# A preln attention and experts block: the projection's result laid out in DRAM by head, kind and part instead of by kind and head

## The chip, the cores and the metric

The program runs on one core of one Trainium2 chip. The metric is the device time of one execution in microseconds. The kernel before was timed three times: 2131.0 us median, 2126.59 lowest, 2137.7 highest. One execution was also recorded by the hardware profiler; all rows below come from it.

## The reference

Eight sequences of 1024 tokens with 256 features go through one attention layer (16 heads of 16 features) and one layer of eight experts. Cut to what matters here:

```python
x = x + attention(layernorm(x), Wq, Wkv, Wout, bout)
x = x + experts(layernorm(x), gate_w, ln_w, ln_b, fc1s, b1s, fc2s, b2s)

def attention(x, Wq, Wkv, Wout, bout):              # x: (8, 1024, 256)
    q, kv = split(x @ Wq), split(x @ Wkv)           # (8 * 16 heads, 1024, 16)
    q, kv = rotary(q), rotary(kv)                   # keys and values are the same tensor
    att = einsum('bmd,bnd->bmn', q * 16 ** -0.5, kv)
    out = einsum('bij,bjd->bid', softmax(att), kv)
    return merge(out) @ Wout + bout
```

The experts each take the 1024 tokens that score highest for them, normalise them again, run two layers with a gelu between, and add the weighted result to the tokens' rows.

## The kernel before

The program is one sequence of stages. Each engine (TensorE, VectorE, ScalarE, GpSimd, and SyncE, which only issues DMAs) runs its own list of instructions in order, and semaphores tie the lists together. A DMA adds to its semaphore when it lands.

**Projection (`project`).** The eight sequences are cut into tiles of 128 tokens, 64 tiles in all, eight to a sequence. A tile is centred (ScalarE), turned (TensorE), multiplied with both weight matrices at once (TensorE), rotated (VectorE, GpSimd), and turned back so that features stand on partitions (TensorE, `ps_rT`). `back` on ScalarE writes the rounded upper part of the turned result to `parts[:, s, :, 0, ...]` and the untouched tokens-by-features copy to `values`; `low_part` on VectorE writes the rest, `parts[:, s, :, 1, ...]`. So every number of q and k is held as two parts, high and low (`CUTS = 2`). `steps` runs all of this with fixed lags: turned back is 10 steps behind, the low part 11.

The buffers `parts` and `values` hold two sequences (`SEQS = 2`), sequence number modulo two. When all eight tiles of a sequence are there, `store` on SyncE writes them to DRAM: for each of four blocks (q or k, heads 0 to 7 or 8 to 15) one DMA of 128 partitions by 8 KB, 1 MB each, and then one DMA of 1 MB of `values`. `back` may start on a sequence only when the sequence two before has been stored: at its first tile it waits for `parts_out[s]` and `v_out[s]` (lines 334 to 337). The same list of SyncE loads the input, four tiles (512 KB) at a time, between the stores: `load`, in the order that `body` in `sync` gives. The input's place comes free when the tile is centred.

**Attention (`attend`).** For each of 64 pairs of heads, SyncE loads (`load`, lines 500 to 521) a 128 KB block of values and, for each of the two heads, the rows of q and k. The product of two numbers in two parts is taken as three terms along the contraction: 48 rows of q against 48 rows of k, high with high, low with high, high with low. In the kernel before, the rows of q for a head are 32 rows in which high and low of one feature follow each other, then 16 rows of high; of k, the 16 high rows each written twice in a row (a DMA whose source has a step of 0), then 16 low rows. Three buffers turn round, so a pair's rows are loaded two pairs ahead. The first three pairs are loaded by `load_first`, which SyncE issues between the stores of the sixth and of the seventh sequence. TensorE computes scores twice for each pair: first for the row maxima (`sm`, reduced by VectorE at line 764), later, with two more rows that carry the maxima, for the exponentials (`st`, read by ScalarE at line 851). The first pair's maxima are taken as soon as the projection has left its banks (`banks_free`), and its turned maxima are written by ScalarE's queue (`first_max_rows`). On SyncE, the attention begins with `stored`, which waits for all stores.

After each pair, SyncE moves the attended block, its denominators and the scaled result through DRAM: `fetch` (lines 600 to 609), `fetch_rden`, `put_on` (lines 619 to 624). The last of these views its 32 source partitions as 16 rows by two:

```python
sp.dma_start(on_dram[one(q.n), h * DH:(h + 1) * DH].rearrange("o r (c x) -> (o c) r x", c=HALVES),
             on[h * ROWS // 2:(h + 1) * ROWS // 2, q.buf]).then_inc(on_out[q.buf], 16)
```

**The rest.** Output projection, residual, second normalisation and gate (`finish`), choice of the tokens (`choose`), and the experts. The change doesn't touch them.

Of the kernel before, what the change touches and what calls it, by code (L numbers as in the profile page):

```python
# [16 lines left out]
F32 = mybir.dt.float32  # L17
# [8 lines left out]
P = 128  # L26
B, N, D = 8, 1024, 256
H, DH = 16, 16
# [71 lines left out]
def project(nc, ctx, own, x, w_qkv, rot_cos, rot_sin, ident_d, parts_dram, v_dram):  # L100
# [64 lines left out]
    def sync(sp, load_first):  # L165
        def load(it, g):
            if past(it):

                sp.wait_ge(xc_done, it * STEP + ((g + 1) * GROUP - STEP))
            sp.dma_start(xb[:, g * GROUP:(g + 1) * GROUP],  # L170
                         x_v[bass.ds(it * GROUPS + g, 1)].rearrange("o p i d -> p (o i) d")).then_inc(x_in[g], 16)

        def store(it, s):

            done = it * STEP + (s + 1) * TILES
            sp.wait_ge(high_done, done)
            sp.wait_ge(low_done, done)
            for c in range(4):
                kind, chunk = c // 2, c % 2
                sp.dma_start(  # L180
                    parts_dram[kind, bass.ds((it * SEQS + s) * H + chunk * 8, 8)].rearrange("h d u n -> (h d) (u n)"),
                    parts[:, s, c].bitcast(F32).rearrange("p u n -> p (u n)")).then_inc(parts_out[s], 16)
            sp.wait_ge(values_done, done)
            sp.dma_start(v_dram[:, bass.ds((it * SEQS + s) * PAIRS, PAIRS)].rearrange("p r n -> p (r n)"),
                         values[:, s].rearrange("p r i h e -> p (r i h e)")).then_inc(v_out[s], 16)

        def body(it):

            load(it + 1, 0)
            if past(it):  # L190
                store(it - 1, 1)
            load(it + 1, 1)
            load(it + 1, 2)
            store(it, 0)
            load(it + 1, 3)

        load(0, 0)
        sp.dma_start(w[:], w_qkv.rearrange("(c p) n -> p c n", p=P)).then_inc(consts_in, 16)
        sp.dma_start(ident[:], ident_d).then_inc(consts_in, 16)
        sp.dma_start(cosb[:], rot_cos).then_inc(consts_in, 16)  # L200
        sp.dma_start(sinb[:], rot_sin).then_inc(consts_in, 16)
        for g in range(1, GROUPS):
            load(0, g)
        for it in range(PASSES - 1):
            body(it)
        store(PASSES - 2, 1)
        sp.wait_ge(parts_out[0], 16 * 4)
        sp.wait_ge(v_out[0], 16)
        load_first(sp)
        for s in range(SEQS):  # L210
            store(PASSES - 1, s)

    def stored(sp):

        for s in range(SEQS):
            sp.wait_ge(parts_out[s], 16 * 4 * PASSES)
            sp.wait_ge(v_out[s], 16 * PASSES)

    def banks_free(pe):
# [96 lines left out]
    def scalar(act):  # L316
        def centre(it, k, n):
            act.wait_ge(mv_done, n - n % GROUP + GROUP)
            if past(n, 2):

                act.wait_ge(xT_done, n - 1)
            nc.scalar.activation(xc[:, k % 2], xb[:, k], ACT.Identity, bias=mv[:, k, 0:1], scale=-1.0
                                 ).then_inc(xc_done, 1)

        def turned_tokens(it, k, n):
            act.wait_ge(xT_done, n + 1)
            if past(n, 2):

                act.wait_ge(q_done, n - 1)
            nc.scalar.copy(xcT[:, k % 2], ps_xT[:, k % 2, 0:DC]).then_inc(xcT_done, 1)  # L330

        def back(it, k, n):
            s, i = k // TILES, k % TILES
            if i == 0 and past(it):

                act.wait_ge(parts_out[s], 16 * 4 * it)
                act.wait_ge(v_out[s], 16 * it)
            act.wait_ge(rT_done, n + 1)
            nc.scalar.copy(parts[:, s, :, 0, i * P:(i + 1) * P], ps_rT[:, k % 2]).then_inc(high_done, 1)
            nc.scalar.copy(values[:, s, :, i],  # L340
                           rot[:, k % 2, D:2 * D].rearrange("p (r h d) -> p r h d", h=2, d=DH)
                           ).then_inc(values_done, 1)

        def body(j):
            for stage, lag in ((centre, CENTRE), (turned_tokens, TURN), (back, BACK)):
                n = tile(j, lag)
                if n:
                    stage(*n)

        steps(body, BACK)  # L350
# [42 lines left out]

HEAD_ROWS = 64
DATA_ROWS = 3 * DH
QK_RUNS = 2


def attend(nc, ctx, own, parts_dram, v_dram, max_dram, o_dram, rden_dram, on_dram):
# [58 lines left out]
    drained = a.sem("a_drained")  # L458
    pv_done = a.sem("a_pv_done")
    evac_done = a.sem("a_evac_done")  # L460
    QK_LOADS = 2 * 2 * QK_RUNS

    class Pair:

# [37 lines left out]
    def load(sp, q):  # L502
        if not (q.p is not None and q.p < 3):

            sp.wait_ge(filled, (q.n - 2) * FILLS)
            sp.wait_ge(v_placed, q.n - 2)
        sp.dma_start(v_raw[:, q.buf].rearrange("p i h e -> p (i h e)"),
                     v_dram[:, bass.ds(q.n, 1)].rearrange("p o n -> p (o n)")).then_inc(v_in[q.buf], 16)
        for h in range(2):
            both = slice(HEAD_ROWS * h, HEAD_ROWS * h + CUTS * DH)  # L510
            third = slice(both.stop, both.stop + DH)
            q_parts, k_parts = [parts_dram[kind, bass.ds(q.n * 2 + h, 1)] for kind in range(2)]
            sp.dma_start(qb[both, q.buf, :].bitcast(F32),
                         q_parts.rearrange("o d u n -> (o d u) n")).then_inc(qk_in[q.buf], 16)
            sp.dma_start(qb[third, q.buf, :].bitcast(F32),
                         q_parts[:, :, 0].rearrange("o d n -> (o d) n")).then_inc(qk_in[q.buf], 16)
            sp.dma_start(kb[both, q.buf, :].bitcast(F32),
                         k_parts[:, :, 0].rearrange("o d n -> (o d) n").unsqueeze(1).to_broadcast([DH, CUTS, N])
                         ).then_inc(qk_in[q.buf], 16)
            sp.dma_start(kb[third, q.buf, :].bitcast(F32),  # L520
                         k_parts[:, :, 1].rearrange("o d n -> (o d) n")).then_inc(qk_in[q.buf], 16)

    def first_max_rows(eng):
        q = Pair(0, 0, 0)
# [1329 lines left out]
def project_attend_finish(nc, stores, later, t, parts, values, maxima, o, rden, on, table, out, gate):  # L1854


    with ExitStack() as ctx:
        with ExitStack() as own:
            (second, load_pairs, set_buffers, attended, banks_left, invert_second, invert_last, scale_second, scale_last,
             settle_second, settle_last) = attend(nc, ctx, own, parts, values, maxima, o, rden,  # L1860
                                                  on)
        early = Early(nc, ctx)
        with ExitStack() as own:
            first, stored, banks_free = project(nc, ctx, own, t["x"], t["w_qkv"], t["rot_cos"], t["rot_sin"], t["ident"],
                                                parts, values)
        third, load_next, finished = finish(nc, ctx, ctx, early, stores, t["x"], on, table, out, gate)
        block = ctx.enter_context(nc.Block())

        @block.sync
        def _(sp):  # L1870
            def load_finish(sp, s):
                load_next(sp, attended, s)

            def load_constants(sp, k):
                if k == 0:
                    early.load(sp, t["w_out"], t["w_gate"])
                else:
                    later.load(sp, t, k - 1)

            early.load_bias(sp, t["b_out"], t["ident"])  # L1880
            first.sync(sp, load_pairs)
            second.sync(sp, stored, load_finish, load_constants)
            third.sync(sp, attended, settle_second, settle_last)

        @block.tensor
        def _(pe):
            first.tensor(pe)
            second.tensor(pe, banks_free)
            third.tensor(pe, banks_left)

        @block.vector
        def _(dve):
            early.split_bias(dve)
            first.vector(dve)
            second.vector(dve)
            third.vector(dve, {4: invert_second, 8: invert_last})

        @block.scalar
        def _(act):
            first.scalar(act)  # L1900
            second.scalar(act)
            third.scalar(act)

        @block.gpsimd
        def _(pool):
            set_buffers(pool)
            first.gpsimd(pool)
            second.gpsimd(pool)
            third.gpsimd(pool, {8: scale_second, 12: scale_last})
# [3 lines left out]

def block_kernel(nc, t, out):

    parts = nc.dram_tensor("qkv_parts", (2, B * H, DH, CUTS, N), F32).ap()
    values = nc.dram_tensor("values", (P, B * PAIRS, TILES * 2 * DH), F32).ap()
    maxima = nc.dram_tensor("turned_maxima", (NP, P, 32), F32).ap()
    o = nc.dram_tensor("attended", (NP, 2, HALVES, 2 * DH, CHUNK), F32).ap()
    rden = nc.dram_tensor("reciprocal_denominators", (NP, P, 2 * N // P), F32).ap()  # L1920
# [73 lines left out]
```

## Time and profile before

| | |
|---|---|
| median of three runs | 2131.0 us |
| the profiled execution, device time | 2131.0 us |
| its span in the profile | 2129.2 us |
| TensorE busy, VectorE busy | 93%, 89% of the span |
| the projection | from the start to about 174 us |
| the attention | about 174 to 1490 us |
| DMA, mean over the span | 106 GB/s |
| DMA in slices 2 to 4 (53 to 213 us) | 309, 302, 230 GB/s |

The device time holds the span and 1.8 us around it. "Idle before" in a row of the trace is the time for which the engine stood still just before that instruction, with what ended it. The DMA share is a mean over 16 DMA engines: 1.00 means that all 16 were moving data all the time, and a value slightly over 1 comes from packets that overlap.

### The profile page before, as it was taken

To read this page: it belongs to the slowest core of one execution; us is meant where nothing else is said; L and a number is where in the kernel's file an instruction comes from. 1 tells how busy PE (TensorE), PEld (TensorE's weight loads), DVE (VectorE), ACT (ScalarE), POOL (GpSimd) and SP (SyncE) were. 2 spreads that over 40 slices of the span, in tenths; PEclk is the share of its full clock that TensorE was granted. 3 is DMA by queue.
4 is the path that set the end of the run, shared out by engine and by line. 5 is a ranking of instruction groups with operands and counts; after the bars stand their busy time and mean duration, and the time that the engine had idled before them with its cause. 6 is when DMAs were issued, how large, how long until landed. Compare 5 with 4: busy or idle time off the path is not lost. (4 is left out here: it accounts for less than half of the span.)

```text
span 2129.2 us, 52718 instructions
## 1 busy us (share of the span) xinstructions
PE 1976.5 (93%) x16620; PEld 1029.0 (48%) x16620; DVE 1888.5 (89%) x3093; ACT 1472.5 (69%) x2778; POOL 560.9 (26%) x767
## 2 busy tenths in 40 slices
PE   7997999999999999999999999999896159999998
PEld 4553333333333333333333333333585148999997
DVE  8998899999999999999999999998487788888863
ACT  4662788888888888888888888888543034444443
POOL 5661010101101101011011011111484016555653
PEclk9996899999999999999999999999997569999999
DMA  4886232222222222222222222223493024434332
GB/s 175 309 302 230 57 90 77 86 73 82 86 69 88 79 76 85 74 82 86 69 88 81 75 86 74 80 86 118 139 333 135 17 89 95 92 83 107 85 68 28
DMA packets 156363, 225.60 MB, mean 106 GB/s; under 512 B 52115, under 2 KB 111862, under 8 KB 151158
## 3 DMA queue, kind: packets, MB, share of 16 engines
q1 hardware_dynamic: 135526, 198.86, 29.5%
q0 software_dynamic: 12288, 17.05, 4.8%
q10 hardware_dynamic: 8464, 8.67, 1.2%
q8 instruction: 40, 0.66, 0.1%
q14 instruction: 45, 0.37, 0.1%
HBM read 130.35 MB, written 94.09 MB: 105 GB/s over the span
## 5 line engine op out<-in xcount | busy, mean ns | idle before, releaser
L764 DVE TENSOR_REDUCE a_mx<-a_sm 128x2 f32<-128x1024 f32 x1024 | 1233.8, 1221 | 45.9 <-PE a_sm L717 29.7
L851 ACT ACTIVATE a_prob<-a_st 128x512 f32<-128x512 f32 x2048 | 1112.7, 597 | 198.6 <-PE a_st L686 164.7
L717 PE MATMUL a_sm<-a_k,a_q 48*128 48x512 f32 x2048 | 758.3, 459 | 10.0 <-DVE a_mx L764 8.4
L686 PE MATMUL a_st<-a_q,a_k 50*128 50x512 f32 x2048 | 759.6, 452 | 1.7 <-DMA a_q<-a_mrow 1.7
L704 PE MATMUL a_pv<-a_prob,a_v 128*32 128x256 f32 x8192 | 658.9, 394 | 23.5 <-ACT a_oraw L858 20.5
L686 PEld LDWEIGHTS a_st<-a_q,a_k 50*128 50x128 f32 x2048 | 308.0, 186 | 427.8 <-ACT a_prob L851 419.7
L704 PEld LDWEIGHTS a_pv<-a_prob,a_v 128*32 128x32 f32 x8192 | 162.1, 108 | 408.3 <-ACT a_prob L851 212.6
L717 PEld LDWEIGHTS a_sm<-a_k,a_q 48*128 48x128 f32 x2048 | 301.4, 189 | 22.1 <-DVE a_mx L764 20.1
L1766 ACT ACTIVATE e_hT<-e_ps_h,e_b1b 128x512 f32<-128x512 f32 x128 | 88.2, 689 | 207.1 <-PE e_ps_h L1803 197.1
L826 POOL TENSOR_TENSOR a_v<-a_v_raw,a_zero 128x256 f32<-128x256 f32 x64 | 39.6, 621 | 672.0 <-PE a_pv L704 672.0
L1803 PE MATMUL e_ps_o<-e_w_high,e_hT_high 128*128 128x256 f32 x512 | 146.0, 285 | 0.0
L1803 PE MATMUL e_ps_o<-e_w_high,e_hT_low 128*128 128x256 f32 x512 | 144.9, 283 | 0.4 <-issue 0.4
L1803 PE MATMUL e_ps_o<-e_w_low,e_hT_high 128*128 128x256 f32 x512 | 144.8, 283 | 0.0
L816 POOL TENSOR_TENSOR a_nsplit<-a_nm,a_zero 128x16 fp32r<-128x16 f32 x64 | 14.4, 226 | 488.9 <-DVE a_nm L772 488.9
L1656 DVE TENSOR_TENSOR e_hT_low<-e_hT,e_hT_high 128x512 fp32r<-128x512 f32 x128 | 86.4, 689 | 45.3 <-ACT e_hT_high L1772 35.8
L367 PE MATMUL p_ps_q<-p_w,p_xcT 128*128 128x512 f32 x256 | 122.9, 603 | 1.7
L1719 POOL TENSOR_TENSOR e_ahead<-l_row_no 128x1 f32<-128x1 f32 x72 | 49.4, 686 | 248.4 <-DVE e_idx L1612 158.5
L1742 POOL DMA_INDIRECT out_dram<-e_ob,e_idx x64 | 110.9, 1732 | 13.8 <-issue 8.7
L1803 PE MATMUL e_ps_h<-e_yT_high,e_w_high 128*128 128x512 f32 x256 | 101.9, 398 | 0.0
L1803 PE MATMUL e_ps_h<-e_yT_low,e_w_high 128*128 128x512 f32 x256 | 101.0, 395 | 0.0
L1803 PE MATMUL e_ps_h<-e_yT_high,e_w_low 128*128 128x512 f32 x256 | 100.6, 393 | 0.0
L1803 PEld LDWEIGHTS e_ps_o<-e_w_high,e_hT_low 128*128 128x128 f32 x512 | 98.1, 192 | 0.6 <-issue 0.6
(142 smaller groups left out, 2165.8 us busy)
## 6 DMA issues: line engine op xcount, KB each, us to landing
qkv_parts<-p_parts SPq DMA_DIRECT2D x32, 1024.0 KB, 8.2
a_q<-qkv_parts SPq DMA_DIRECT2D x128, 128.0 KB, 2.5
a_k<-qkv_parts SPq DMA_DIRECT2D x128, 128.0 KB, 2.9
attended<-a_oraw SPq DMA_DIRECT2D x64, 256.0 KB, 2.1
e_w<-in_fc_dram SPq DMA_DIRECT2D x16, 1024.0 KB, 5.5
token_table<-f_tab ACTq DMA_DIRECT2D x8, 1056.0 KB, 7.2
p_x<-in_x_dram SPq DMA_DIRECT2D x16, 512.0 KB, 5.7
values<-p_values SPq DMA_DIRECT2D x8, 1024.0 KB, 12.3
```

The costliest lines, as they stand in the source:

```text
L367: mm = nc.tensor.matmul(ps_q[:, k % 2], xcT[:, k % 2, c], w[:, c], start=(c == 0), stop=(c == DC - 1))
L686: nc.tensor.matmul(st[:, slot % RING], kb[rows, q.buf, jt * P:(jt + 1) * P], qb[rows, q.buf, ic * CHUNK:(ic + 1) * CHUNK], start=True, sto ...
L704: mm = nc.tensor.matmul(pv[row:row + 2 * DH, cols], vb[:, q.buf, jt, h, :], prob[:, jt % 2, h, start:start + QUARTER], start=(jt == 0 and ...
L717: mm = nc.tensor.matmul(sm[:, slot, h], qb[rows, q.buf, qt * P:(qt + 1) * P], kb[rows, q.buf, kc * CHUNK:(kc + 1) * CHUNK], start=True, st ...
L764: nc.vector.tensor_reduce(mx[:, qt, kc, :], sm[:, slot], AX.X, ALU.max, negate=True).then_inc(max_done, 1)
L826: nc.gpsimd.tensor_tensor(vb[:, q.buf, :, :, 0:DH], v_raw[:, q.buf], zero[:].unsqueeze(3).to_broadcast([P, TILES, 2, DH]), ALU.add).then_i ...
L851: nc.scalar.activation(prob[:, jt % 2, h, ic * CHUNK:(ic + 1) * CHUNK], st[:, slot % RING], ACT.Exp, scale=DH ** -0.5).then_inc(drained, 1)
L1656: nc.vector.tensor_tensor(group_of(hT_low, g), hT[:, g % 4], group_of(hT_high, g), ALU.subtract).then_inc(hT_low_done, 1)
L1719: nc.gpsimd.tensor_tensor(ahead[:], row_no[:], row_no[:], ALU.add).then_inc(ahead_done, 1)
L1742: nc.gpsimd.indirect_dma_start(out=out_rows, out_offset=bass.IndirectOffsetOnAxis(ap=idx[:, k, i:i + 1], axis=0), in_=ob[:, i], in_offset= ...
L1766: nc.scalar.activation(hT[:, g % 4], ps_h[:, g % 3], ACT.Gelu_apprx_tanh, bias=b1b[:, k, g % FC:g % FC + 1]).then_inc(gelu_done, 1)
L1803: return nc.tensor.matmul(to, weights, moving, start=first, stop=last)
```

## The change

The DRAM tensor of q and k was ordered (kind, head, feature, part, token). It is now ordered (head, kind, part, feature, token). The tensor of values was ordered (partition, pair, numbers of the pair); it is now (sequence, pair, partition, numbers). Nothing in the chip's own memories moves, except that the rows of q and k of a head now stand part after part: q as 16 high, 16 low, 16 high, k as 16 high, 16 high, 16 low. The three terms of the product are the same, in another order.

What it does to the DMAs:

- A store of 128 partitions by 8 KB becomes two, one for each part, of 128 partitions by 4 KB. A block of eight heads is no longer one piece of DRAM: each head's 16 rows are, 64 KB, and the next head's stand 256 KB further. There are eight such stores for a sequence in place of four, and 64 in place of 32 in all.
- The store of the values writes eight pieces of 1 KB from each partition in place of one piece of 8 KB.
- The loads of q and k stay eight for a pair, of 32 or 16 rows of 4 KB; each now reads one piece of DRAM. The load of the values reads one piece of 128 KB, where it read 128 pieces of 1 KB 64 KB apart.
- The waits count the larger number of stores.

```diff
@@ project, sync: store
             for c in range(4):
                 kind, chunk = c // 2, c % 2
-                sp.dma_start(
-                    parts_dram[kind, bass.ds((it * SEQS + s) * H + chunk * 8, 8)].rearrange("h d u n -> (h d) (u n)"),
-                    parts[:, s, c].bitcast(F32).rearrange("p u n -> p (u n)")).then_inc(parts_out[s], 16)
+                for part in range(CUTS):
+                    sp.dma_start(
+                        parts_dram[bass.ds((it * SEQS + s) * H + chunk * 8, 8), kind, part],
+                        parts[:, s, c, part].bitcast(F32)).then_inc(parts_out[s], 16)
             sp.wait_ge(values_done, done)
-            sp.dma_start(v_dram[:, bass.ds((it * SEQS + s) * PAIRS, PAIRS)].rearrange("p r n -> p (r n)"),
-                         values[:, s].rearrange("p r i h e -> p (r i h e)")).then_inc(v_out[s], 16)
+            sp.dma_start(v_dram[bass.ds(it * SEQS + s, 1)].rearrange("o r p n -> p (o r) n"),
+                         values[:, s].rearrange("p r i h e -> p r (i h e)")).then_inc(v_out[s], 16)
@@ project, sync
-        sp.wait_ge(parts_out[0], 16 * 4)
+        sp.wait_ge(parts_out[0], 16 * 4 * CUTS)
@@ project, stored
-            sp.wait_ge(parts_out[s], 16 * 4 * PASSES)
+            sp.wait_ge(parts_out[s], 16 * 4 * CUTS * PASSES)
@@ project, scalar: back
-                act.wait_ge(parts_out[s], 16 * 4 * it)
+                act.wait_ge(parts_out[s], 16 * 4 * CUTS * it)
@@ attend
-QK_RUNS = 2
+Q_RUNS = ((0, 0, 2), (2 * DH, 0, 1))
+K_RUNS = ((0, 0, 1), (DH, 0, 2))
-    QK_LOADS = 2 * 2 * QK_RUNS
+    QK_LOADS = 2 * (len(Q_RUNS) + len(K_RUNS))
@@ attend: load
-                     v_dram[:, bass.ds(q.n, 1)].rearrange("p o n -> p (o n)")).then_inc(v_in[q.buf], 16)
+                     v_dram[bass.ds(q.n, 1)].rearrange("o p n -> (o p) n")).then_inc(v_in[q.buf], 16)
         for h in range(2):
-            both = slice(HEAD_ROWS * h, HEAD_ROWS * h + CUTS * DH)
-            third = slice(both.stop, both.stop + DH)
-            q_parts, k_parts = [parts_dram[kind, bass.ds(q.n * 2 + h, 1)] for kind in range(2)]
-            sp.dma_start(qb[both, q.buf, :].bitcast(F32),
-                         q_parts.rearrange("o d u n -> (o d u) n")).then_inc(qk_in[q.buf], 16)
-            sp.dma_start(qb[third, q.buf, :].bitcast(F32),
-                         q_parts[:, :, 0].rearrange("o d n -> (o d) n")).then_inc(qk_in[q.buf], 16)
-            sp.dma_start(kb[both, q.buf, :].bitcast(F32),
-                         k_parts[:, :, 0].rearrange("o d n -> (o d) n").unsqueeze(1).to_broadcast([DH, CUTS, N])
-                         ).then_inc(qk_in[q.buf], 16)
-            sp.dma_start(kb[third, q.buf, :].bitcast(F32),
-                         k_parts[:, :, 1].rearrange("o d n -> (o d) n")).then_inc(qk_in[q.buf], 16)
+            for kind, (buf, runs) in enumerate(((qb, Q_RUNS), (kb, K_RUNS))):
+                for row, part, parts in runs:
+                    row += HEAD_ROWS * h
+                    sp.dma_start(buf[row:row + parts * DH, q.buf, :].bitcast(F32),
+                                 parts_dram[bass.ds(q.n * 2 + h, 1), kind, part:part + parts]
+                                 .rearrange("o s d n -> (o s d) n")).then_inc(qk_in[q.buf], 16)
@@ block_kernel
-    parts = nc.dram_tensor("qkv_parts", (2, B * H, DH, CUTS, N), F32).ap()
-    values = nc.dram_tensor("values", (P, B * PAIRS, TILES * 2 * DH), F32).ap()
+    parts = nc.dram_tensor("qkv_parts", (B * H, 2, CUTS, DH, N), F32).ap()
+    values = nc.dram_tensor("values", (B, PAIRS, P, TILES * 2 * DH), F32).ap()
```

SyncE's list in the projection, where the first and the second sequence are stored; `-` is the kernel before, `+` the changed one, and the numbers are the shape of a DMA's destination, `x4` four such DMAs:

```order
-L180 DMA qkv_parts<-p_parts 128x2048 x4
-L184 DMA values<-p_values 128x2048
+L181 DMA qkv_parts<-p_parts 8x16x1024 x8
+L185 DMA values<-p_values 128x8x256
 L170 DMA p_x<-in_x_dram 128x4x256 x2
```

The places of the stores among the loads of the input stay. The outermost size of the stores' destination goes from 128 to 8. In the attention, this piece of SyncE's list holds a pair's loads and the small transfers of earlier pairs; first the kernel before:

```order
L507 DMA a_v_raw<-values 128x256
L513 DMA a_q<-qkv_parts 32x1024
L515 DMA a_q<-qkv_parts 16x1024
L517 DMA a_k<-qkv_parts 32x1x1024
L520 DMA a_k<-qkv_parts 16x1024
```

and the changed kernel at the same place, for the first of the pair's heads, with the scaled result's DMA (`put_on`) that both have a few rows on:

```order
L509 DMA a_v_raw<-values 128x256
L515 DMA a_q<-qkv_parts 32x1024
L515 DMA a_q<-qkv_parts 16x1024
L515 DMA a_k<-qkv_parts 16x1024
L515 DMA a_k<-qkv_parts 32x1024
L619 DMA attended_normalised<-a_on 2x16x512 x2
```

The number and the sizes of a pair's loads stay; of k, the short one now comes ahead of the long one.

## Rows read from the trace of the kernel before

**Rows 1.** Page, part 1 and 2: busy time, and 40 slices of 53.2 us.

```profile
PE 1976.5 (93%) x16620; PEld 1029.0 (48%) x16620; DVE 1888.5 (89%) x3093; ACT 1472.5 (69%) x2778; POOL 560.9 (26%) x767
DMA  4886232222222222222222222223493024434332
```

**Rows 2.** Windows of the projection: busy us and count by engine, clock, DMA share, GB/s.

```profile
40.00:60.00 20.00, 19.73 (x84) 11.28 (x83) 19.91 (x52) 12.47 (x32) 12.74 (x13) 1.00 0.83 315
60.00:80.00 20.00, 19.73 (x85) 11.28 (x84) 19.91 (x51) 12.47 (x32) 12.64 (x13) 1.00 0.84 316
```

**Rows 3.** Timeline of SyncE's DMA issues in the projection: start, us, what.

```profile
40.93 3.10 SPq L180 DMA_DIRECT2D qkv_parts<-p_parts  x4
60.65 3.12 SPq L180 DMA_DIRECT2D qkv_parts<-p_parts  x4
80.38 3.09 SPq L180 DMA_DIRECT2D qkv_parts<-p_parts  x4
139.58 3.69 SPq L180 DMA_DIRECT2D qkv_parts<-p_parts  x4
```

**Rows 4.** Windows: all engines on stores, first sequence and the last two.

```profile
43.00:52.00 9.00, 8.87 (x35) 4.93 (x35) 8.96 (x24) 6.08 (x16) 5.41 (x5) 1.00 1.02 420
172.00:190.00 18.00, 11.63 (x32) 4.45 (x31) 16.08 (x15) 1.18 (x3) 1.44 (x3) 0.50 1.01 427
```

**Rows 5.** Windows in the attention: `attended_normalised` alone, then `a_num` alone.

```profile
302.70:303.85 1.15, 1.15 (x16) 0.37 (x12) 1.15 (x1) 1.07 (x3) 0.00 (x0) 1.00 0.13 50
311.00:311.80 0.80, 0.80 (x14) 0.17 (x10) 0.79 (x2) 0.72 (x3) 0.00 (x0) 1.00 0.26 102
```

**Rows 6.** Timeline of SyncE's issues around those two windows.

```profile
300.61 1.61 SPq L623 DMA_DIRECT2D attended_normalised<-a_on  x2
302.43 0.64 SPq L617 DMA_DIRECT2D a_rrep<-reciprocal_denominators  x1
...
308.46 0.55 SPq L608 DMA_DIRECT2D a_num<-attended  x1
309.20 1.57 SPq L542 DMA_DIRECT2D a_q<-turned_maxima  x2
```

**Rows 7.** Window of the first loads of the input, pieces of 1 KB.

```profile
8.00:12.00 4.00, 1.53 (x5) 1.12 (x6) 3.68 (x19) 1.78 (x5) 1.63 (x4) 1.00 0.93 297
```

**Rows 8.** Timeline of ScalarE: `back` at the first and last tile of sequence 8.

```profile
158.95 0.59 ACT L339 CAST p_parts<-p_ps_rT 128x512 fp32r<-128x512 f32 x1 [0.89 <-PE p_ps_rT L376]
...
172.91 0.58 ACT L339 CAST p_parts<-p_ps_rT 128x512 fp32r<-128x512 f32 x1 [0.63 <-PE p_ps_rT L376]
```

**Rows 9.** Windows at the projection's end: TensorE's clock.

```profile
168.00:171.00 3.00, 1.03 (x9) 0.72 (x8) 2.76 (x6) 1.78 (x4) 2.11 (x3) 1.00 1.02 197
171.40:174.50 3.10, 1.14 (x6) 0.77 (x6) 1.38 (x2) 1.78 (x4) 2.04 (x4) 0.50 1.03 427
```

**Rows 10.** Timeline of TensorE at its first matmuls, before the clock's first record.

```profile
10.43 1.09 PE L358 MATMUL p_ps_xT<-p_ident,p_xc 128*128 128x128 f32 x4 [10.43 <-ACT p_xc L322]
11.56 3.37 PE L367 MATMUL p_ps_q<-p_w,p_xcT 128*128 128x512 f32 x4
14.76 0.38 PE L358 MATMUL p_ps_xT<-p_ident,p_xc 128*128 128x128 f32 x2
```

**Rows 11.** Waits of SyncE's list up to 240 us: for whom, total, times, longest.

```profile
SPq L534 <- DVE a_mrow L782: 24.4, 1, 24.4
```

**Rows 12.** Waits of SyncE's list, 240 to 1450 us.

```profile
SPq L535 <- DVE a_mrow L782: 255.5, 60, 8.0
SPq L507 <- PE a_st L686: 163.8, 60, 3.0
```

**Rows 13.** Windows: the first pairs' loads of 16 and 32 rows; steady attention.

```profile
165.00:170.00 5.00, 3.77 (x18) 2.00 (x16) 4.52 (x10) 2.67 (x6) 3.01 (x3) 1.00 1.08 173
260.00:280.00 20.00, 19.65 (x192) 7.30 (x192) 19.44 (x20) 17.50 (x34) 2.31 (x4) 1.00 0.29 84
```

**Rows 14.** Page, part 6: DMA issues, KB each, median us from issue to landing.

```profile
a_q<-qkv_parts SPq DMA_DIRECT2D x128, 128.0 KB, 2.5
a_k<-qkv_parts SPq DMA_DIRECT2D x128, 128.0 KB, 2.9
turned_maxima<-a_mrow SPq DMA_DIRECT2D x63, 16.0 KB, 1.4
```

More of the change, by code:

```diff
@@ L1859, in project_attend_finish @@
             (second, load_pairs, set_buffers, attended, banks_left, invert_second, invert_last, scale_second, scale_last,
-             settle_second, settle_last) = attend(nc, ctx, own, parts, values, maxima, o, rden,
+             settle_second, settle_last) = attend(nc, ctx, own, parts, values.rearrange("b r p n -> (b r) p n"), maxima, o, rden,
                                                   on)
```

## The prediction

> **What bounds the kernel now.** I read the page's busy shares first [rows 1]: TensorE stands at 93% and VectorE at 89%, so a change that moves only DMAs must first make a DMA late before it costs anything. Then the DMA digits of the same page: 8, 8 and 6 in slices 2 to 4, which are the projection, then 2 nearly everywhere. The projection is where the DMA engines are near their limit. Windows of 20 us there [rows 2] show TensorE busy 19.73 and VectorE 19.91 of 20 us, and beside them a DMA share of 0.83 to 0.84. So the projection is bound by VectorE and TensorE, and the DMAs fit under it with a sixth to spare. The pace is in the issue times of the stores [rows 3]: 40.93, 60.65, 80.38, and the sixth at 139.58, so 19.73 us for a sequence of eight tiles. The attention (share 0.29 in [rows 13]) has DMA time in plenty: the digits there are 19.65 of 20 us for TensorE and 19.44 for VectorE.
>
> **The stores of q and k: how many DMA engines take part.** This step decides the case. In [rows 4] stores of 128 partitions by one piece each run at a share of 1.01 to 1.02 and 420 to 427 GB/s, so all 16 engines move, 26 GB/s each. The changed stores have a destination of 8 x 16 x 1024. The trace of before holds two DMAs of that kind. `put_on` writes 32 partitions to a destination of 2 x 16 x 512; two of them were issued from 300.61 [rows 6], and while they alone move data the share is 0.13 at 50 GB/s [rows 5]. 0.13 of 16 is two engines, at 25 GB/s each. `fetch` reads `a_num` from a source whose outermost size is 4 (2 heads by 2 halves) into 64 partitions: share 0.26 and 102 GB/s [rows 5], which is four engines at 25.5. In both, the number of engines is the outermost size of the side that has fewer. By that, a store with 8 outermost runs on eight engines, at half of 420 to 427 GB/s, which is 210 to 213.
>
> The Trainium skill, page "DMA: Bandwidth & Descriptors", section "Why a DMA increments its semaphore by 16 and not by 1", says that a DMA uses the largest number up to 16 that divides the slowest size that isn't 1 of both sides. By that rule the stores would use 8, the time forecast below; by the partition count alone they would use 16, the first rival. The two windows of two and four engines agree with the page.
>
> **A sequence's DMA time on the eight busy engines.** The others idle meanwhile, since a DMA's engines take their pieces in order and the stores follow each other.
>
> - Parts: 4 blocks x 1.049 MB = 4.19 MB at 210 GB/s = 20.0 us (bounds: 19.6 at 213; 21.8 if mixed traffic costs some 9% as an estimate from 0.83 x 19.73 = 16.4 us of share in a sequence, where the bytes at 420 GB/s need 15.0).
> - Values: 1.05 MB on 16 engines, now in pieces of 1 KB. The input's loads have pieces of that size: 297 GB/s at share 0.93 [rows 7], 319 GB/s when full, so 3.3 us, where the 8 KB pieces took 2.5.
> - Input: 0.52 MB a load, 1.6 us each at the same rate, two for a sequence.
>
> Together 20.0 + 3.3 + 3.2 = 26.5 us, against a pace of 19.73. It no longer fits.
>
> **Who waits.** `back` at the first tile of a sequence waits for the store two sequences before. ScalarE then stands, with centring for TensorE queued behind, so TensorE and VectorE stand too one tile later. Follow the DMAs: the first store is issued at 40.93; data arrive 1.4 us after issue (the landing time of a 16 KB DMA, [rows 14]), so the engines start at 42.3. From there they never run dry until the sixth store is done: it is ready at most 20 us after `back` is let go, while the fifth takes 23.3 or more. That makes six stores of 23.3 = 139.8, and between them nine loads of the input (two after each of the first four stores, one after the fifth) at 1.6 = 14.4. The sixth store lands at 42.3 + 139.8 + 14.4 = 196.5. `back` of the eighth sequence waits for it. In the trace before, it starts at 158.95 [rows 8]. The delay is 37.5 us. The first stall is at the third sequence (store 1 lands at about 65.6, `back` asks near 60), the later ones are 6 to 7 us each; the sum of stalls is the same 37.5.
>
> The input's loads queue behind the stores as well. The load after the fourth store feeds a tile that is wanted just after `back` has been released by that same store, so it is late by 0 to 2 us; I take 0.5.
>
> **What comes after.** From 158.95 the rest of the projection took 15 us before. TensorE's granted clock fell to 0.5 at 171.4 after some idle time (1.03 busy of 3 us, [rows 9]), the lower of its levels 1.2 and 2.4 GHz, so stalls of 6 us with TensorE idle will bring it down too. At the kernel's start [rows 10], TensorE took 4.3 us for two tiles without turning back at the lower rate, 2.2 us a tile, before the rows turn fast at 14.76: 4 us of full work brought the clock up. With turning back that is an estimated 3.3 us a tile at the lower clock against 2.47. Within the stalls' period it is hidden (8 x 3.3 = 26.4, no more than 26.5); after the last stall it costs about 2 us, bounds 0 and 6.
>
> The seventh and eighth stores and the nine loads of each of the first three pairs follow on the same engines. The loads, issued ahead of the seventh store, are there by about 204, before the projection ends at 174.2 + 39 = 213. Seventh and eighth end near 204 + 46.6 = 251. `stored` lets SyncE go then; it was let go at 197 and then waited 24.4 us for the second pair's maxima [rows 11], which come 39 us later now, near 261. So 10 us of cover is left and it costs nothing; without it each us counts. The first maxima's eight small DMAs on ScalarE's queue, however, now share two engines with a running store. TensorE waits for them; I take 1.5 us (0 to 6).
>
> **The loads in the attention.** SyncE's own waits [rows 12] are 255.5 us for VectorE and 163.8 for TensorE, so neither its time nor a landing of 2.5 to 2.9 us [rows 14], two pairs ahead of use, is on the path. One contiguous read may be shorter; gain 0, bounds 0 and -2 over all pairs. If that cover were gone, 0.3 us on 64 pairs would be some 20 us, but a pair's 0.92 MB need 5.3 us at the 173 GB/s of [rows 13], out of about 20.
>
> **Sum.** 37.5 + 0.5 + 2 + 1.5 = 41.5 on 2131.0 (the profiled execution's own time, span 2129.2 and 1.8 around it, equal to the median). 2172.
>
> **The rivals.**
>
> - *No change, since the stores still use 16 engines.* The source does have 128 partitions in its outermost size, as the stores before. Then a sequence needs 10.0 + 3.3 + 3.2 = 16.5 us under 19.73, all hidden: 2131, not slower. Against it: `put_on`, also with its partitions on the source side, got two engines.
> - *The stores run slower than eight engines can.* Each of the eight reads 16 neighbouring partitions in order, and 64 KB that stand 256 KB apart are written together. In [rows 13], loads into 16 or 32 partitions keep all engines busy (1.08) at only 173 GB/s, so how partitions are spread can cost a factor of 2.4. If pairs of engines hinder each other by half, parts need 40 us, and the sixth store lands at 42.3 + 6 x 43.3 + 14.4 = 316: delay 157, 2290. Half of that effect gives 2230. Against it: the four engines into 64 partitions went at 25.5 GB/s each [rows 5]. The Trainium skill, "SBUF — State Buffer", section "Door 1: The DMA port swizzle", puts partitions 32 apart on one port, by which the first and the third of the eight engines would share one while in step, and this rival's time would come out; the row of four engines, of which two pairs stood 32 apart, doesn't bear it out.
> - *Faster through the loads*, if contiguous reads help where I see no wait. It needs the stores to cost nothing as well, and the bound of 2 us gives 2129; a gain above 0.5% would need more than any row shows.
>
> **Chances.** Eight engines, 2172, own range 2160 to 2192: 0.76. No change: 0.11. Slower than eight: 0.10. Something faster: 0.03. A measurement of this kernel can tell 0.5%, about 10.7 us. Slower by more than that: 0.86; within: 0.11; faster: 0.03. The range, from the edge of no change to halfway into the second rival: 2138 to 2225.
>
> **What would show it.** In the profile after: a DMA share of about 0.5 to 0.6 in the projection with some 210 to 250 GB/s, stores issued some 26 us apart rather than 19.7, ScalarE's line `back` waiting for DMA `values` or `qkv_parts` in six stalls that sum to 37 us, and the attention's windows unchanged. A share near 0.84 and a pace of 19.7 would prove the first rival; a store rate near 107 GB/s the second. Wrong would also be a stall of SyncE's `stored` past the second pair's maxima.

## The result and the profile after

The changed kernel takes 2191.5 us (median of 4 runs, 2186.7 to 2195.3), the kernel before 2130.4. The ratio is 1.030, with a 95% interval from 1.027 to 1.034: slower by 61 us. Forecast were 2172 and a range of 2138 to 2225. The direction and the main mechanism were as forecast; the size was 61 us where 41.5 were expected, half as much again. The profiled execution of the changed kernel took 2197.4 us with a span of 2195.6, so its trace has 66.4 us more than that of before.

The page of the changed kernel, parts 1, 2 and 6 (the last: bytes of one DMA, and the median time to landing where the trace has one), to be laid beside [rows 1, 14]:

```profile
PE 1989.7 (91%) x16620; PEld 1034.6 (47%) x16620; DVE 1892.5 (86%) x3093; ACT 1471.8 (67%) x2778; POOL 562.9 (26%) x767
DMA  3667623233323323322332332333486033343432
qkv_parts<-p_parts SPq DMA_DIRECT2D x64, 512.0 KB
a_q<-qkv_parts SPq DMA_DIRECT2D x128, 128.0 KB, 2.8
a_k<-qkv_parts SPq DMA_DIRECT2D x128, 128.0 KB, 2.9
```

VectorE and TensorE run the same instructions (busy 1892.5 and 1989.7 us against 1888.5 and 1976.5) in a longer span. The DMA digits of the projection are spread over one slice more and are lower, 6, 6, 7, 6, where they were 8, 8, 6. So the projection got longer while its DMAs were less busy on average. The loads of q and k land no sooner than before.

Windows of the changed kernel: stores of q and k at the first and the third sequence, then the steady attention (busy us and count by engine, clock, DMA share, GB/s):

```profile
49.00:55.00 6.00, 5.86 (x23) 3.16 (x23) 5.96 (x18) 4.37 (x12) 3.97 (x5) 1.00 0.51 209
101.00:110.00 9.00, 9.00 (x31) 5.06 (x30) 7.58 (x20) 3.94 (x11) 4.78 (x4) 0.79 0.53 212
340.00:360.00 20.00, 19.65 (x194) 7.30 (x192) 19.44 (x20) 17.50 (x34) 2.05 (x5) 1.00 0.37 92
```

Against [rows 4] the share is 0.51 in place of 1.02 and the rate 209 GB/s in place of 420. That is eight engines, each as fast as before. In the attention TensorE and VectorE are busy 19.65 and 19.44 us of 20, exactly as in [rows 13].

ScalarE's line `back` (now line 340), at the first tile of the third to the eighth sequence; the bracket holds the idle time before it and what ended that:

```profile
71.69 0.58 ACT L340 CAST p_parts<-p_ps_rT 128x512 fp32r<-128x512 f32 x1 [11.47 <-DMA values<-p_values]
98.40 0.58 ACT L340 CAST p_parts<-p_ps_rT 128x512 fp32r<-128x512 f32 x1 [6.92 <-DMA values<-p_values]
125.62 0.58 ACT L340 CAST p_parts<-p_ps_rT 128x512 fp32r<-128x512 f32 x1 [7.34 <-DMA values<-p_values]
152.98 0.58 ACT L340 CAST p_parts<-p_ps_rT 128x512 fp32r<-128x512 f32 x1 [7.43 <-DMA values<-p_values]
183.43 0.59 ACT L340 CAST p_parts<-p_ps_rT 128x512 fp32r<-128x512 f32 x1 [10.56 <-DMA values<-p_values]
208.65 0.58 ACT L340 CAST p_parts<-p_ps_rT 128x512 fp32r<-128x512 f32 x1 [5.19 <-DMA values<-p_values]
```

The six idle times sum to 48.9 us. The eighth sequence is let go at 208.65, against 158.95 in [rows 8]: 49.7 us late.

The waits of the changed kernel up to 300 us (for whom, us in total, times, longest), and the issue of the first pair's maxima rows on ScalarE's queue with the first matmul of the scores for the exponentials, which waited for them:

```profile
ACT p_parts L340 <- DMA values<-p_values: 48.9, 6, 11.5
PE a_st L682 <- DMA a_q<-a_mrow: 14.4, 1, 14.4
DVE p_stats L233 <- DMA p_x<-in_x_dram: 1.6, 3, 0.8
```
```profile
246.58 11.50 ACTq L527 DMA_DIRECT2D a_q<-a_mrow  x8
266.29 0.76 PE L682 MATMUL a_st<-a_q,a_k 50*128 50x512 f32 x1 [14.39 <-DMA a_q<-a_mrow]
```

The kernel before issued these rows at:

```profile
196.25 5.84 ACTq L531 DMA_DIRECT2D a_q<-a_mrow  x8
```

and TensorE waited 1.7 us for them. So these scores start at 266.3 in place of 203.3, 63 us later, of which 12.7 come from this second wait (14.4 less 1.7) and the rest from the projection. After that, the attention takes 1304.9 us against 1303.9, and everything behind it 624.4 against 622.0. Sum: 63.0 + 1.0 + 2.4 = 66.4.

### The profile page after: what moved, and what is told of

The parts are those of the page before. It is cut to its first block and busy times, and to the rows that moved or that the text cites. A ratio compares the mean times of both kernels' runs of the same rounds, so it can differ in the third digit from the quotient of the medians.

```text
span 2195.6 us, 52636 instructions
## 1 busy us (share of the span) xinstructions
PE 1989.7 (91%) x16620; PEld 1034.6 (47%) x16620; DVE 1892.5 (86%) x3093; ACT 1471.8 (67%) x2778; POOL 562.9 (26%) x767
## 5 line engine op out<-in xcount | busy, mean ns | idle before, releaser
L682 PE MATMUL a_st<-a_q,a_k 50*128 50x512 f32 x2048 | 759.4, 452 | 15.5 <-DMA a_q<-a_mrow 14.4
L1762 ACT ACTIVATE e_hT<-e_ps_h,e_b1b 128x512 f32<-128x512 f32 x128 | 88.2, 689 | 210.3 <-PE e_ps_h L1799 196.5
L812 POOL TENSOR_TENSOR a_nsplit<-a_nm,a_zero 128x16 fp32r<-128x16 f32 x64 | 14.4, 226 | 501.6 <-DVE a_nm L768 501.6
L368 PE MATMUL p_ps_q<-p_w,p_xcT 128*128 128x512 f32 x256 | 133.2, 646 | 0.3
L340 ACT CAST p_parts<-p_ps_rT 128x512 fp32r<-128x512 f32 x64 | 37.5, 586 | 108.5 <-PE p_ps_rT L377 59.5
L303 POOL TENSOR_TENSOR p_rot<-p_tcos,p_tsin 128x512 f32<-128x512 f32 x64 | 81.4, 1273 | 111.1 <-ACT p_values L341 93.9
```

What stands on the lines that cost most here:

```text
L303: nc.gpsimd.tensor_tensor(rot[:, k % 2], t_cos[:, k % 2], t_sin[:, k % 2], ALU.add).then_inc(rot_done, 1)
L368: mm = nc.tensor.matmul(ps_q[:, k % 2], xcT[:, k % 2, c], w[:, c], start=(c == 0), stop=(c == DC - 1))
L682: nc.tensor.matmul(st[:, slot % RING], kb[rows, q.buf, jt * P:(jt + 1) * P], qb[rows, q.buf, ic * CHUNK:(ic + 1) * CHUNK], start=True, sto ...
L1762: nc.scalar.activation(hT[:, g % 4], ps_h[:, g % 3], ACT.Gelu_apprx_tanh, bias=b1b[:, k, g % FC:g % FC + 1]).then_inc(gelu_done, 1)
```

## The experiments

**How many engines, against how many and how small stores.** Two kernels are each other's mirror. The first keeps everything of the kernel before, and only puts an unused row behind each head's 16, so that heads don't join in DRAM (the edit is cut; the loads leave the unused row out as well):

```diff
-    parts = nc.dram_tensor("qkv_parts", (2, B * H, DH, CUTS, N), F32).ap()
+    parts = nc.dram_tensor("qkv_parts", (2, B * H, DH + 1, CUTS, N), F32).ap()
-                    parts_dram[kind, bass.ds(..., 8)].rearrange("h d u n -> (h d) (u n)"),
+                    parts_dram[kind, bass.ds(..., 8), 0:DH].rearrange("h d u n -> h d (u n)"),
```

> The kernel before with its own order of q and k in DRAM, its four stores of 8 KB pieces for a sequence and its own loads. One thing is changed: each head's 16 rows in DRAM are followed by one unused row, so a store's destination is 8 x 16 x 2048 instead of 128 x 2048. Theory (the number of DMA engines is the outermost size, here 8): DMA share near 0.5 while parts are stored, a pace of 26 to 27 us for a sequence, ScalarE waits for the stores some 45 us in all, and about 14 us for the first maxima rows: 2180 to 2195. Rival 1 (more and smaller DMAs are what costs, since the changed kernel has eight stores of 4 KB pieces): as before, 2131. Rival 2 (heads 256 KB apart in DRAM cost): heads are 136 KB apart here, so most of the loss goes: 2131 to 2150.

Measured: 2192.9 us (2187.8 to 2195.3), ratio 1.028 (1.020 to 1.036). Its two waits that answer to those above, from the waits up to 420 us:

```profile
ACT p_parts L340 <- DMA values<-p_values: 45.2, 6, 11.3
PE a_st L687 <- DMA a_q<-a_mrow: 16.0, 1, 16.0
```

This is the changed kernel's loss, in full and in the same two waits, with four stores of 8 KB pieces and the old loads. Neither the number and size of the stores nor the distance of 256 KB (here it is 136) nor the new order of rows is needed for it.

The second has the changed kernel's eight stores of 4 KB pieces, in a layout in which each is one run of DRAM (cut: the loads follow the layout, and the waits count eight stores):

```diff
-    parts = nc.dram_tensor("qkv_parts", (2, B * H, DH, CUTS, N), F32).ap()
+    parts = nc.dram_tensor("qkv_parts", (2, CUTS, B * H, DH, N), F32).ap()
+                for part in range(CUTS):
+                    sp.dma_start(
+                        parts_dram[kind, part, bass.ds(..., 8)].rearrange("h d n -> (h d) n"),
+                        parts[:, s, c, part].bitcast(F32)).then_inc(parts_out[s], 16)
```

> The changed kernel's number and size of stores (eight for a sequence, 4 KB pieces) in a layout (kind, part, head, feature, token), so that each store is one run of 512 KB and its destination is 128 x 1024. The loads keep the order of rows of the kernel before (q as 16 x 2 rows), the values keep the layout before. Theory: 16 engines, everything hidden, 2131 (within 0.3%). Rival 1 (number and piece size of the stores cost): 2150 to 2190. This and the padded kernel are each other's mirror.

Measured: 2128.7 us (median of 10 runs), ratio 0.998 (0.995 to 1.001), no change. A window of it with stores at work, and its wait for the maxima rows:

```profile
43.00:49.00 6.00, 5.87 (x25) 3.29 (x24) 6.00 (x14) 4.00 (x11) 3.58 (x4) 1.00 1.02 406
```
```profile
PE a_st L687 <- DMA a_q<-a_mrow: 1.7, 1, 1.7
```

The share is back at 1.02. ScalarE's `back` waits for no DMA in this trace. The padded kernel differs from the kernel before in nothing but the unused row, and so in the outermost size of the stores' destination; the joined one has the number and the piece size of the changed kernel's stores. So it is this size that separates 2129 from 2193.

**Does the number follow the size?** One unused row behind each two heads gives a destination of 4 x 32 x 2048 (in the edit above, groups of two heads in place of one).

> As the kernel with one unused row behind each head, but one unused row behind each two heads, so that a store's destination is 4 x 32 x 2048. Theory: four engines at 25.5 to 26.5 GB/s each, parts of a sequence need 40 us, values and input some 3 to 6 beside them, so a pace of 43 to 46 us; the sixth store lands near 42 + 6 x 44 = 306 instead of before 159, and the last two stores (another 86 us) end after the second pair's maxima are wanted, so the sync list becomes late as well by 20 to 40 us: 2280 to 2340. Rival (only whether the rows join counts, not how many outermost groups there are): about as the kernel with 8 groups.

Measured: 2314.8 us, a single run. A window of stores, and the waits up to 420 us:

```profile
49.00:55.00 6.00, 5.87 (x23) 3.15 (x22) 5.96 (x18) 4.34 (x12) 4.11 (x5) 1.00 0.25 102
```
```profile
ACT p_parts L340 <- DMA values<-p_values: 156.5, 6, 30.4
PE a_st L687 <- DMA a_q<-a_mrow: 21.2, 1, 21.2
PE a_st L687 <- DMA a_q<-turned_maxima: 9.1, 1, 9.1
```

A share of 0.25 at 102 GB/s is four engines at 25.5 GB/s. Outermost 128, 8 and 4 thus give 16, 8 and 4 engines. The third wait is the new one that was expected when the last stores outlast the second pair's maxima; it is 9.1 us, where SyncE was expected to be late by 20 to 40. The rival, that only the joining of rows counts, expected the time of the kernel with eight groups, 2193, and falls.

**The values.** First the changed kernel with the values back in their old order (cut: the load and the tensor go back with it):

```diff
-            sp.dma_start(v_dram[bass.ds(it * SEQS + s, 1)].rearrange("o r p n -> p (o r) n"),
-                         values[:, s].rearrange("p r i h e -> p r (i h e)")).then_inc(v_out[s], 16)
+            sp.dma_start(v_dram[:, bass.ds((it * SEQS + s) * PAIRS, PAIRS)].rearrange("p r n -> p (r n)"),
+                         values[:, s].rearrange("p r i h e -> p (r i h e)")).then_inc(v_out[s], 16)
```

> The changed kernel with the values in the order before (stores of 8 KB pieces, loads of 1 KB rows 64 KB apart); q and k as in the changed kernel. Theory: each sequence's store is shorter by 0.8 us of transfer on the eight busy engines (3.3 against 2.5), so the sixth lands 5 us earlier: 2185 to 2189. Rival (pieces of 1 KB of values, which all 16 engines carry while eight are behind, upset the order and are behind the 10 us that the forecast of the sixth store's landing missed): 2175 to 2182.

Measured: 2189.6 us (2182.0 to 2191.3), ratio 1.025 (1.017 to 1.033). The profiled execution waits 52.7 us at `back` and 11.3 us for the maxima rows, 64.0 together against 63.3 in the changed kernel: the first term did not shrink. The rival, that the small pieces cost 10 us or more, falls. The theory had 2185 to 2189; its 5 us are within the scatter of the runs and neither shown nor excluded.

Then the kernel before with the values alone in the new order (the same lines the other way round, with q and k as before):

> The kernel before with the values alone in the changed layout (stores of 1 KB pieces, loads from one run of 128 KB); q and k as before. Theory: the store's destination is 128 x 8 x 256, so it stays on 16 engines, costs under 1 us more for a sequence beneath a pace of 19.7 with a sixth of DMA time free, and the loads are waited for by nobody: same as before within 0.3%. Rival (the values' layout has a cost or a gain of its own, in the first pairs' loads or in the attention): over 5 us either way.

Measured: 2126.8 us (median of 10), ratio 1.000 (0.997 to 1.003). Where all 16 engines store, the values' layout has no cost and no gain: a window from 40 to 60 us has VectorE at 19.91 us of 20 as in [rows 2], with a DMA share of 0.86 in place of 0.83.

**The wait for the first maxima rows.** In the changed kernel, the stores of the last two sequences are held until these rows have landed (cut: the wait's way from one stage to the other):

```diff
+    def hold_stores(sp):
+        sp.wait_ge(first_m_in, 16 * 2 * BLOCKS)
@@ project, sync
         load_first(sp)
+        hold(sp)
         for s in range(SEQS):
             store(PASSES - 1, s)
```

> The changed kernel, but the sync list issues the stores of the last two sequences only when the first pair's maxima rows have landed in the rows of q. Theory (the wait of 14.4 us for these rows comes from their eight small DMAs sharing two of the eight busy engines with the stores): that wait falls to the 1.7 us of the kernel before and the rows need about 7 us from first issue to last landing, as before; in return the two stores start near 253 instead of 219 and 246, take about 48 us, and end near 301, some 15 to 20 us after the second pair's maxima are there, so TensorE has a new wait for the turned maxima of the second pair. In sum 2185 to 2205. Rival (the rows' DMAs are slow for another cause, such as the lower clock or the issue on ScalarE's own queue): the wait stays at 10 us or more while no store runs.

Measured: 2226.3 us (2222.7 to 2234.7), ratio 1.046 (1.041 to 1.051), above the 2185 to 2205 expected. Its eight issues of maxima rows, two of its waits up to 420 us, and the stores on SyncE with the transfer of the second pair's maxima that now follows them:

```profile
249.72 5.83 ACTq L528 DMA_DIRECT2D a_q<-a_mrow  x8
```
```profile
PE a_st L686 <- DMA a_q<-turned_maxima: 38.1, 1, 38.1
PE a_st L686 <- DMA a_q<-a_mrow: 1.7, 1, 1.7
```
```profile
256.62 12.02 SPq L181 DMA_DIRECT2D qkv_parts<-p_parts  x8
268.68 1.41 SPq L185 DMA_DIRECT2D values<-p_values  x1
270.19 28.37 SPq L181 DMA_DIRECT2D qkv_parts<-p_parts  x8
298.60 2.18 SPq L185 DMA_DIRECT2D values<-p_values  x1
318.54 0.36 SPq L532 DMA_DIRECT2D turned_maxima<-a_mrow  x1
```

The question it was made for is answered: with no store beside them, the eight DMAs are issued in 5.83 us and TensorE waits 1.7 us, both as before, though TensorE's clock is at the same lower level. So the stores made them slow. My miss is in the other half. The two held stores need from 256.6 to 318.5, which is 62 us where I had put 48, and TensorE waits 38.1 us for what stands behind them. Two windows show where it went:

```profile
286.00:294.00 8.00, 0.00 (x0) 0.00 (x0) 0.00 (x0) 0.00 (x0) 0.00 (x0) 0.69 0.49 139
310.00:319.00 9.00, 0.00 (x0) 0.00 (x0) 0.00 (x0) 0.00 (x0) 0.00 (x0) 0.50 0.19 65
```

The second of the stores starts with 8 us at 139 GB/s although eight engines are busy, and at the end a share of 0.19 over 9 us says that most of the eight are done and the last are still at work. Neither was in the 48 us, as neither was in the forecast. What the whole kernel lost beyond these waits (2226 against 2191) is not split up.

**Where the stores' time beyond 23.3 us goes.** Windows of the changed kernel, of the one with an unused row behind each head, and of the one with four engines, over the first microseconds of the first store:

```profile
44.00:46.00 2.00, 2.00 (x6) 0.99 (x7) 2.00 (x5) 1.24 (x4) 2.00 (x2) 1.00 0.49 86
46.00:48.00 2.00, 2.00 (x10) 1.16 (x9) 2.00 (x5) 1.56 (x4) 0.66 (x2) 1.00 0.49 156
48.00:50.00 2.00, 2.00 (x10) 1.23 (x9) 2.00 (x5) 1.20 (x4) 0.90 (x2) 1.00 0.50 203
```
```profile
44.00:46.00 2.00, 1.87 (x10) 1.09 (x9) 2.00 (x6) 1.19 (x4) 1.92 (x3) 1.00 0.45 98
46.00:48.00 2.00, 2.00 (x10) 1.18 (x9) 2.00 (x6) 0.82 (x3) 1.41 (x2) 1.00 0.47 123
48.00:50.00 2.00, 2.00 (x10) 1.10 (x9) 2.00 (x6) 1.24 (x4) 1.26 (x1) 1.00 0.50 172
```
```profile
44.00:46.00 2.00, 2.00 (x8) 0.99 (x9) 2.00 (x6) 1.10 (x4) 2.00 (x2) 1.00 0.24 57
```

The share is 0.45 to 0.50 from the first microseconds: eight engines are busy. But they move 86 to 98 GB/s, less than half of what the same eight move a little later. Four engines start the same way, at 57 GB/s where 98 to 102 follow. The stores with 16 engines don't start so (406 GB/s over 43 to 49 us above). Against 209 GB/s, the three windows of the changed kernel lack the bytes of 1.7 us.

The slow start is not the first store's alone, and it can last longer. Windows of the changed kernel at the start of the sixth store and in the eighth:

```profile
179.00:181.00 2.00, 0.00 (x0) 0.00 (x0) 0.00 (x0) 0.00 (x0) 0.00 (x0) 0.73 0.53 105
250.00:254.00 4.00, 1.56 (x4) 0.54 (x4) 3.31 (x3) 0.00 (x0) 0.00 (x0) 0.50 0.48 144
```

In the eighth store the rate stays at 127 to 149 GB/s from 246 to 258, and the maxima rows' small DMAs, which run in that time, are not needed for it: in `hold` they were done before, and the last store started as slowly.

This is the second rival in part: engines that are busy and move at about half their rate, at a store's start and not all through it. What holds them there (a way into the chip's memory, or the DRAM) was not tried and stays open. The Trainium skill, "SBUF — State Buffer", section "Door 1: The DMA port swizzle", would have the first and third engine on one port while in step, which fits a rate that starts at half and recovers. The four-engine load of [rows 5], whose engines stood in the same relation, ran at full rate, and no run here moves the partitions apart to show it.

## Why the prediction was right, and where it was too small

**Number of engines: right.** Two engines for a size of 2 and four for 4 in the trace of before led to eight for 8. The share of 0.51 at 209 GB/s, where 210 were forecast, and the kernels with 16 and 4 engines show it. The Trainium skill, "DMA: Bandwidth & Descriptors", section "Why a DMA increments its semaphore by 16 and not by 1", gives the largest number up to 16 that divides the slowest size, other than 1, of both sides, and the sizes 2, 4, 8 and 128 seen here all agree with it.

**The store's time: the mis-sized term.** The sum had 23.3 us for each store of a sequence, six of them in a row, and no start-up. The sixth landed at 208.6 instead of 196.5. 6 of these 12 us were lost at the first store already (71.7 against 65.6). The intervals after it were 26.7, 27.2, 27.4, 30.5 and 25.2 against 26.5, four times, and 24.9.

That four of these five lie within 1 us of the forecast is partly luck. The trace's record of single pieces, read store by store, has the pieces of q and k of the first six stores at work for 25.4, 23.9, 24.3, 24.5, 25.8 and 26.3 us, where the sum had 20.0. Between the last piece of one store and the first of the next lie 2.8, 2.7, 2.8, 2.4 and 1.0 us, where the sum had 6.5 for the values and two loads of the input. So one term was 4 to 6 us too small and the other about 4 us too large. Of the excess in the first term, some 2 us are the slow start; at its end the eight engines finish one after another (90% of the first store's pieces had started at 64.5, the last ended at 68.5), and those that are ahead go on with values and input, which is how I read the short gaps. The fifth interval is 4 us over the forecast: the pieces of q and k took 25.8 us, some 1.5 more than in the stores before, and ScalarE was let go 5.7 us after the last of them in place of 3.2 to 3.5, while the sixth store was in its slow start (105 GB/s above).

I had slow engines as a rival with its own price of 157 us and no weight in the likeliest case, where a fraction of it belonged. The share of 0.5 says that eight engines are busy, not that they are fast. (A slip in the sum: 4.19 MB at 213 GB/s are 19.7 us, not 19.6; it changes nothing.)

**Who waits: right.** `back` waited six times, for the store two sequences before, and nothing else in the projection waited long for a DMA. The loads of the input, forecast late by 0 to 2 us, came 1.6 us late in three waits.

**The clock: covered, as forecast.** Windows of the changed kernel around the first stall:

```profile
65.00:69.00 4.00, 0.00 (x0) 0.00 (x0) 0.00 (x0) 0.00 (x0) 0.00 (x0) 0.78 0.73 239
69.00:75.00 6.00, 1.96 (x4) 1.16 (x5) 1.87 (x4) 3.02 (x8) 2.17 (x3) 0.50 0.70 231
```

TensorE does nothing from 65 to 69, and the granted clock falls to the lower level, 1.2 GHz (0.50 over 69 to 75); over 84 to 96 it is 1.00 again, and so in each sequence. From `back` of the eighth sequence to its last tile it takes 14.6 us (208.65 to 223.24), against 14.0 in [rows 8], so this cost 0.6 us where 2 were put.

**The first maxima rows: mis-sized by a factor of more than eight.** The forecast had 1.5 us, with 6 as its bound. It was 12.7 (14.4 less the 1.7 of before). The step named the right two engines and priced their sharing too low. Eight DMAs were issued in 11.50 us in place of 5.84, and the last landed 8 us after that. Each puts eight pieces on each of two engines. In a taking of turns piece by piece, every one of them waits for a 4 KB piece of a store, 0.16 us at 25.5 GB/s: 64 x 0.16 = 10 us, a sum that could have been made beforehand. The `hold` run shows that the stores are the cause, and the record of single pieces bears out the turns: from 255.2 to 265.7 most of the 128-byte pieces of these rows start some 0.16 us apart, in one series and from 260 on in two interleaved ones, where in `hold` all 16 of a DMA start within 0.1 us. Before 255 it was slower still: the first piece left 4.9 us after the first issue, in the slow stretch of the eighth store, against 1.4 us in the kernel before.

**The cover of the last stores: too small, yet it held.** I gave it 10 us. The end of the stores came near 280 where 251 was forecast, and the second pair's maxima near 284, so 4 us were left (SyncE waited 4.3 us for them, where [rows 11] had 24.4). Of the 29 us by which the stores ended late, 12 are the sixth store's. The loads of the first three pairs had 7.5 us in the forecast, from 196.5 to 204; at the 173 GB/s that it cites for such loads, their 2.75 MB need 15.9, and in the trace the seventh store was issued at 218.8, 10 us after the sixth had landed at 208.6, while the DMAs moved 179 GB/s (200 to 220 us). The rest is the slow start and the uneven end of the last two stores, 46.6 us in the forecast. In `hold` and with four engines it was gone, and a third wait appeared.

**The loads in the attention: no gain, as forecast**: 2.8 and 2.9 us to landing, and the same windows.

The 61 us of the comparison and the 66.4 of the one profiled execution differ by the scatter of single runs; the terms here sum to the latter.

## What to carry to other kernels

Before changing a layout in DRAM, look at the outermost size of every DMA's two sides, for stores as for loads: a 128-partition tile that ends in eight separate blocks moves at half speed, and nothing in the program's bytes or count of DMAs shows it. The cheap look in a profile is at the DMA share while that transfer is alone: 0.5 with more waiting behind it is not spare capacity but a limit of eight engines. And when a transfer grows beyond its cover, price also what shares its engines at its end, small DMAs above all, piece by piece.

## What the runs showed of the hardware that I had not expected

- Eight engines storing 16 neighbouring partitions each start the first store at 86 to 98 GB/s while all eight are busy and reach 209 after about 5 us. At the eighth store 127 to 149 GB/s last for 12 us.
- The eight engines don't end together: the last 9 us of the held stores have a share of 0.19 in place of 0.5.
- Small DMAs on another queue are slowed by a factor of two at their issue already (11.50 against 5.84 us for eight), not only at their landing.
- The loads of q (`a_q`) landed in 2.8 us, not sooner than the 2.5 of [rows 14], though the new layout gives each of them one piece of DRAM to read. The joined kernel, where high and low parts stand apart in DRAM, has 2.8 too, and both padded kernels, which keep them side by side, have 2.5.
